# When the turned blocks of a sorted mixture-of-experts stage are made and taken out, and how SyncE reads its table of experts

## The edit

- The turns of segment 0 (coef, x, x) move from the end of the first pass into its last three units, between gate and up and the down projection. The other turns get one table, `TURN_AT`, which gives each a unit of a segment's opening double or of the second pass, at the same place within the unit. None is left behind a segment's loop.
- ScalarE and VectorE take out a turned block before their other work of that unit (ScalarE just after its silu); they took it last.
- SyncE stores the weights of segment s + 1 inside the opening double of segment s, and the rows of segment 2 ahead of the weights of segment 1. The last two coefficient loads of the first pass move behind the reading of the segment lengths and the third pair's load; one coefficient load of the second pass moves behind the first loads of the scattered rows.
- SyncE's doubles 1 to 3 of a segment are unrolled as nested ifs; the loop begins at 4. The table holds one word per expert in place of two experts packed in a word.
- The splits of two resident weight sets move from VectorE in segment 0 to GpSimd in segment 1.

```diff
-        turns = [("coef", 0), ("x", 0, 0), ("x", 0, 1), ("coef", 1)]
-        for s in range(NS):
-            if s + 1 < NS:
-                turns += [("x", s + 1, 0), ("x", s + 1, 1)]
-            if s + 2 < NS:
-                turns += [("coef", s + 2)]
-            if s > 0:
-                turns += [("y", s - 1, 0), ("y", s - 1, 1)]
-        turns += [("y", NS - 1, 0), ("y", NS - 1, 1)]
+        TURN_AT = ({0: ("coef", 1), 1: ("x", 1, 0), 2: ("coef", 2), 3: ("x", 1, 1)},
+                   {0: ("x", 2, 0), 1: ("coef", 3), 2: ("x", 2, 1), 3: ("y", 0, 0)},
+                   {0: ("x", 3, 0), 1: ("y", 0, 1), 2: ("x", 3, 1), 3: ("y", 1, 0)},
+                   {0: ("y", 1, 1), 3: ("y", 2, 0)},
+                   {0: ("y", 2, 1), 2: ("y", 3, 0), 3: ("y", 3, 1)})
+        turns = [("coef", 0), ("x", 0, 0), ("x", 0, 1)] + [what for at in TURN_AT for what in at.values()]
...
+        TURN_0 = {N1 - 3: ("coef", 0), N1 - 2: ("x", 0, 0), N1 - 1: ("x", 0, 1)}
...
             def experts(k):
-                both = sp.value_load(order[0:1, k:k + 1], min_val=0, max_val=NE * NE - 1)
-                return [sp.snap(both % NE, min_val=0, max_val=NE - 1), sp.snap(both // NE, min_val=0, max_val=NE - 1)]
+                return [sp.value_load(order[0:1, PAIR * k + m:PAIR * k + m + 1], min_val=0, max_val=NE - 1)
+                        for m in range(PAIR)]
...
-            for a in range(5, n_uses_1):
+            for a in range(5, n_uses_1 - 2):
                 coefs_of_use(a)
+            sp.wait_ge(depth_ready, 1)
+            first, doubles = segments(sp)
...
             load_gate_up(third, 0)
+            for a in range(n_uses_1 - 2, n_uses_1):
+                coefs_of_use(a)
             sp.wait_ge(rows_out, 16 * NT)
...
                     load_gate_up(odd, 1)
+                    if isinstance(i, int) and i == 0 and s + 1 < NS:
+                        store_coefs(s + 1)
                     sp.wait_ge(wd_l_ready, n - (N1 + 2))
...
-                if s + 1 < NS and s > 0:
-                    store_coefs(s + 1)
...
-                with sp.If(doubles[s] > 1):
-                    double(1, sp.snap(n0 + 4, min_val=N1 + 4, max_val=N1 + 4 * 80))
-                    later_doubles(sp, n0, doubles[s], lambda n, i: double(i, n), 2)
+                def nested(i):
+                    with sp.If(doubles[s] > i):
+                        double(i, sp.snap(n0 + 4 * i, min_val=N1 + 4, max_val=N1 + 4 * 80))
+                        if i < 3:
+                            nested(i + 1)
+                        else:
+                            later_doubles(sp, n0, doubles[s], lambda n, i: double(i, n), 4)
+                nested(1)
...
@@ tensor
                 gate_up(n, set_of(p)[0], whole, columns(s, b), n % 4)
+                if n in TURN_0:
+                    turn_at(TURN_0[n])
                 if n >= LAG:
                     o, ob, op = first_units[n - LAG]
                     down(n - LAG, set_of(op)[1], (n - LAG) % 4, ob, o if op is None else None)
-                if n == N1 - 2:
-                    turn_segment_coefs(0)
-                elif n == N1 - 1:
-                    turn_segment(0, 0)
             pe.wait_ge(depth_ready, 1)
             first, doubles = segments(pe)
-            turn_segment(0, 1)
-            turn_segment_coefs(1)
...
                 gate_up(n, GU[0], moving, at[0], 0)
+                extra(0)
                 down(n - 3, before[0], 1, 1)
-                extra(0)
...
                 later_doubles(pe, first[s], doubles[s], lambda n, i: later(n, s))
-                if s > 0:
-                    turn_sorted_sums(s - 1, 1)
...
@@ vector
             def double(n, s, extra, opens=False):
                 for u in range(4):
+                    extra(u)
...
                     else:
                         low_gate_up(n + (u - 1), u // 2)
-                    extra(u)
```

More of the change, by code:

```diff
@@ L207, in recurrent_block_kernel @@
         place = sb("place", [P, 2 * NE])
-        order = sb("order", [1, 2 * NPAIR], I32)
+        order = sb("order", [1, 3 * NPAIR], I32)
         level = sb("level", [P, NT])
@@ L590, in store_coefs @@
                                  ).then_inc(coef_s_out, 16)
-            sp.wait_ge(depth_ready, 1)
-            first, doubles = segments(sp)
             def experts_at(k):
-                at = sp.snap(k, min_val=PA, max_val=NPAIR)
-                both = sp.value_load(order[0:1, bass.ds(at, 1)], min_val=0, max_val=NE * NE - 1)
-                return [sp.snap(both % NE, min_val=0, max_val=NE - 1), sp.snap(both // NE, min_val=0, max_val=NE - 1)]
+                return [sp.value_load(order[0:1, bass.ds(k * PAIR + m, 1)], min_val=0, max_val=NE - 1)
+                        for m in range(PAIR)]
             def pair_behind(s, i):
@@ L627, in _ @@
             load_s_coefs(0, 1, 1)
+            load_rows(2)
             store_coefs(1)
             load_row_coefs(3)
-            load_rows(2)
             def segment(s):
@@ L698, in store @@
                 sp.dma_start(out_rows[:, block_columns(k)], res[k % 4]).then_inc(res_out[k % 4], 16)
-            for p in range(3, min(8, N2 // 2)):
+            for p in range(3, N2 // 2 - 1):
                 later_b_coefs(p)
@@ L705, in _ @@
                 sp.dma_start(moe_back[:, block_columns(k)], moe_rows[:, block_columns(k)]).then_inc(moe_in[k // 2], 16)
[L706 to L709, removed]
+                if k == 1:
+                    later_b_coefs(N2 // 2 - 1)
             for k in range(NB):
@@ L968, in totals, with turn_at @@
                   .then_inc(totals_ready, 1)
+            def turn_at(what):
+                kind, *of = what
+                if kind == "coef":
+                    turn_segment_coefs(*of)
+                elif kind == "x":
+                    turn_segment(*of)
+                elif kind == "y":
+                    turn_sorted_sums(*of)
+                elif kind == "add":
+                    turn_moe(*of)
+                else:
+                    turn_back(*of)
             whole = (xh, xl)
@@ L1011, in double @@
                 gate_up(n + 1, GU[0], moving, at[1], 1)
+                extra(1)
                 if before is RING:
@@ L1014, in double @@
                 down(n - 2, before[1], 2, 0)
-                extra(1)
                 pe.wait_ge(gu_l_ready, n - (N1 - 4))
                 gate_up(n + 2, GU[1], moving, at[0], 2)
+                extra(2)
                 down(n - 1, before[2], 3, 1)
-                extra(2)
                 gate_up(n + 3, GU[1], moving, at[1], 3)
+                extra(3)
                 pe.wait_ge(wd_l_ready, n - (N1 - 2))
@@ L1025, in double @@
                     pe.matmul(y_bank(1), zero_w[:, :], xs_h[s % 2][:, at[0]], start=True, stop=True)
-                extra(3)
             RING = (WD[0], WD[1], WD[1])
@@ L1031, in later @@
                 double(n, s, RING, lambda u: None)
[L1033 to L1037, removed]
             def segment(s):
                 def extra(u):
[L1041 to L1046, removed]
+                    if u in TURN_AT[s]:
+                        turn_at(TURN_AT[s][u])
                 last_of_first = tuple(set_of(p)[1] for _, _, p in first_units[-LAG:])
@@ L1061, in _ @@
                 gate_up(end + u, set_of(p)[0], whole, columns(s, b), u % 4)
+                if u in TURN_AT[NS]:
+                    turn_at(TURN_AT[NS][u])
                 if u < LAG:
@@ L1068, in _ @@
                     down(end + (u - LAG), set_of(op)[1], (u - LAG) % 4, ob, 2 * NS + o if op == SECOND[o][0] else None)
-                if u in (3, 4):
-                    turn_sorted_sums(NS - 1, u - 3)
-                elif u in AT_UNIT:
+                if u in AT_UNIT:
                     turn_at(AT_UNIT[u])
@@ L1251, in high_segment, with turned @@
                 act.activation(xs_h[s % 2][:, b * BLK:(b + 1) * BLK], misc, ACT.Copy).then_inc(xs_h_ready, 1)
+            def turned(what):
+                kind, *of = what
+                if kind == "coef":
+                    copy_segment_coefs(*of)
+                elif kind == "x":
+                    high_segment(*of)
             for n in range(N1):
@@ L1261, in _ @@
                 silu(n, b)
+                if n in TURN_0:
+                    turned(TURN_0[n])
                 if n == 1:
@@ L1284, in _ @@
             first, doubles = segments(act)
[L1285 to L1288, removed]
             def double(n, s, extra, sums, opens=False):
@@ L1316, in double @@
                 sums(1)
+                extra(3)
                 high(n + 2, 2)
                 split_gate_up(n + 2, 1)
-                extra(3)
             def segment(s):
                 def extra(u):
[L1323 to L1326, removed]
+                    if u in TURN_AT[s]:
+                        turned(TURN_AT[s][u])
                 double(first[s], s, extra, lambda b: keep_sums(NS + s - 1, b, first[s] + (b - 2)), True)
-                if s == 0:
+                if s == 1:
```

(34 more changed lines are left out.)

## What the kernel has to compute

```python
x = L0_attn_x                      # 16 x 256 tokens, 128 wide
xn = layernorm(x)
s = attn(xn)                       # spectral filter, 24 code bits, corrected and projected back
g = silu(ffn(xn))
return x + s * g

# ffn: 64 experts in 8 groups (4 groups taken, then 8 experts), width 64, and one shared expert
topk_idx, topk_w = route(xn)
coef = zeros((T, E)).at[arange(T)[:, None], topk_idx].add(topk_w)
gate = einsum('th,ehi->tei', xn, Wg)
up   = einsum('th,ehi->tei', xn, Wu)
h = silu(gate) * up * coef[:, :, None]
ffn = einsum('tei,eih->th', h, Wd) + silu(xn @ SWg) * (xn @ SWu) @ SWd
```

## The kernel as it stood

| | us |
|---|---|
| median of three runs | 364.62 (364.48 to 366.72) |
| the profiled execution | 364.94 |
| its span in the trace | 363.1 |
| busy: TensorE / VectorE | 285.6 (79%) / 276.3 (76%) |
| busy: ScalarE / GpSimd | 186.0 (51%) / 181.5 (50%) |

### Profiler output for the unedited kernel

The page is one execution under the profiler, slowest core; times in us unless marked ns, Lnnn a source line. Parts: engine busy times, 40 slices in busy tenths (PEclk is TensorE's granted clock), DMA queues, the critical chain, the costliest instruction groups (busy, mean ns, idle before and its releaser), DMA issues.

```text
span 363.1 us, 5794 instructions
## 1 busy us (share of the span) xinstructions
PE 285.6 (79%) x1252; PEld 226.4 (62%) x1253; DVE 276.3 (76%) x694; ACT 186.0 (51%) x371; POOL 181.5 (50%) x182
## 2 busy tenths in 40 slices
PE   0485937929778999997888398969898997998872
PEld 0384935617656888885666286647676775886751
DVE  5999999992799897966378375857586866887783
ACT  1556362823425656655577064636466663655431
POOL 2145539400136777714244238563855555776643
PEclk9966555987988999999899889998999998999997
DMA  7300000113353964673844534449545440357314
GB/s 246 116 0 2 1 1 0 26 33 60 97 151 109 261 185 140 194 195 89 239 164 120 168 96 145 144 134 255 185 156 159 158 161 29 107 171 226 122 65 168
DMA packets 40341, 46.09 MB, mean 127 GB/s; under 512 B 12016, under 2 KB 30448, under 8 KB 40304
## 3 DMA queue, kind: packets, MB, share of 16 engines
q1 hardware_dynamic: 37744, 40.39, 37.9%
q0 software_dynamic: 2560, 5.31, 4.7%
HBM read 36.14 MB, written 9.54 MB: 126 GB/s over the span
## 4 chain that ended last, share of the span: by engine, by line
PE 32%; DVE 26%; issue 13%; DMA 9%; POOL 8%; SPq 7%; ACT 2%; POOLq 1%; DVEq 0%; ACTq 0%
PE gu_ps L721 7%; PE gu_ps L723 6%; PE gu_ps L722 6%; POOL sgc_all L1833 5%; DMA sfc<-coef_by_rank_sorted 4%; PE y_ps L721 3%; PE y_ps L722 3%; PE y_ps L723 3%; DMA raw_gu<-in_wgu 2%; SPq L518 2%; DVE work L1498 2%; POOL moe_rows L1867 2%; SPq L523 2%; ACT sg_all L1227 2%; DMA xc<-moe_rows 1%
## 5 line engine op out<-in xcount | busy, mean ns | idle before, releaser
L1537 DVE TENSOR_TENSOR y_ps<-y_ps,sgc_all 128x512 f32<-128x512 f32 x84 | 58.6, 698 | 44.1 <-POOL sgc_all L1833 39.3
L1227 ACT ACTIVATE sg_all<-gu_ps 128x512 f32<-128x512 f32 x92 | 54.9, 597 | 51.6 <-PE gu_ps L723 43.3
L1833 POOL TENSOR_TENSOR sgc_all<-sg_all,sfc 128x512 f32<-128x512 f32 x40 | 52.1, 1308 | 53.4 <-ACT sg_all L1227 38.0
L1233 ACT ACTIVATE hh_all<-y_ps 128x512 fp32r<-128x512 f32 x92 | 55.0, 597 | 33.4 <-DVE y_ps L1537 31.7
L1545 DVE TENSOR_TENSOR hl_all<-y_ps,hh_all 128x512 fp32r<-128x512 f32 x92 | 62.6, 680 | 0.0
L1867 POOL DMA_INDIRECT moe_rows<-xc,ids x32 | 32.1, 1003 | 18.4 <-issue 11.0
L1852 POOL DMA_INDIRECT rows_sorted<-xc,pos x32 | 32.6, 1019 | 9.6 <-issue 9.6
L721 PE MATMUL gu_ps<-xs_h,gu_l 128*128 128x512 f32 x44 | 20.3, 460 | 8.4 <-ACT sg_all L1227 7.6
L1833 POOL TENSOR_TENSOR sgc_all<-sg_all,cb_a 128x512 f32<-128x512 f32 x14 | 18.1, 1290 | 17.1 <-ACT sg_all L1227 15.4
L1541 DVE TENSOR_TENSOR sgc_all<-sg_all,cb_a 128x512 f32<-128x512 f32 x26 | 17.9, 688 | 4.0 <-ACT sg_all L1227 3.4
L1826 POOL TENSOR_TENSOR wa_l<-raw_a,wa_h 128x384 fp32r<-128x384 f32 x3 | 3.8, 1279 | 33.5 <-ACT wa_h L1209 33.5
(11 more groups left out here) (290 smaller groups left out, 799.8 us busy)
## 6 DMA issues: line engine op xcount, KB each, us to landing
sfc<-coef_by_rank_sorted SPq DMA_DIRECT2D x22, 512.0 KB, 4.1
cb_a<-coef_by_expert SPq DMA_DIRECT2D x40, 256.0 KB, 3.9
raw_gu<-in_wgu SPq DMA_DIRECT2D x48, 64.0 KB
xc<-rows_sorted SPq DMA_DIRECT2D x4, 528.0 KB, 6.0
x_sb<-in_x SPq DMA_DIRECT2D x8, 256.0 KB, 5.0
xc<-moe_rows SPq DMA_DIRECT2D x8, 256.0 KB, 5.3
out_y<-sfc SPq DMA_DIRECT2D x8, 256.0 KB, 2.0
raw_wd<-in_wd SPq DMA_DIRECT2D x44, 32.0 KB
```

Of the source, the lines that this page charges most:

```text
L1227: act.activation(sg[b], g_bank, ACT.Silu).then_inc(silu_ready, 1)
L1233: act.activation(hh[q], u_bank(q), ACT.Copy).then_inc(hh_ready, 1)
L1537: dve.tensor_tensor(u_bank(q), u_bank(q), by, ALU.mult).then_inc(h_ready, 1)
L1833: pool.tensor_tensor(sgc[b], sg[b], cb[:, b * BLK:(b + 1) * BLK], ALU.mult).then_inc(sgc_ready, 1)
```

## On the chip

The edit cost 1.3% of the run time.

The kernel after takes 366.12 us (median of 20 executions, 362.89 to 375.9), the kernel before 364.39 us (20, 360.43 to 370.37). The ratio is 1.0126, with a 95% interval of 1.0092 to 1.0160: slower by about 4.6 us, where 13 us less was forecast. The two profiled executions took 364.37 us after and 364.94 us before, so their traces are read for where the time lies and not for the total.

A forecast was written before the change was run, and what follows sets the result against it. TensorE, busy most of the sorted stage, could win only its idle time at the segment seams. Terms of 3.5, 6, 2 and 1.5 us summed to 13 us, 364.6 - 13 = 351.6; predicted 351.5 us, 8 in 10 between 344 and 359.

The forecast's parts named there:

- The turns at the end of the first pass: End of first pass: TensorE's waits of 0.62, 1.53 and 1.50 us vanish once turns lie between units; 3.5 us saved.
- The 6.33 us wait of the last turn of segment 0's sums: At 206.53 us, TensorE's wait for VectorE behind a late weight load goes with SyncE's earlier store; 6 us saved.
- both terms: The 3.5 us for segment 0's turns and the 6 us for the wait at 206.53 us, taken together.
- the chain of late loads at the opening of segment 3: TensorE's 3.70 us wait behind SyncE's loop and table reads; unrolling and single words shorten it, 2 us saved.
- 1.5 us more for the second pass's start and the steady doubles: Second pass's start and steady doubles: 1.5 us saved, estimated from the rest of segment 3's opening wait.
- The warning of waits for GpSimd: Some of the 13 us may return as waits for GpSimd, whose scatters meet denser units; no size given.
- The way to the other side: Turns in nearly every unit: TensorE waits for VectorE, 1 us at about 16 turns; about 372 us; slower by over 1%: 0.04.
- The sum: Whole kernel: the savings add to 13 us, 364.6 - 13 = 351.6 us.

## Afterwards

### Why the prediction was wrong

The forecast was 351.5 us, 13 us less; the kernel became 1.26% slower (1.0092 to 1.0160). **The main cause is the table of experts with two words per pair.** SyncE reads it twice per double (two pairs of experts on the two blocks of a segment), and each second word costs it another read. With that undone alone the changed kernel took 356.12 us, 0.986 (0.980 to 0.992) of the time before; put alone into the old kernel it made the ratio 1.036 (1.016 to 1.056; medians 365.11 and 372.72 us). Both directions agree, and the traces have the step: in SyncE's loop the time from one load's issue to the next, across one lookup, went from 0.92 to 1.52 us, and SyncE's period per double in the longest segment from 9.1 to 9.5 us with one word to 10.2 to 10.3 us with two.

Step by step (segments are counted 0 to 3):

- *The turns at the end of the first pass, 3.5 us.* Right, and a little small: segment 0 begins 3.4 us sooner (171.43 instead of 174.80 us), although the first pass itself ran 1.3 us later there in this execution (the third unit from its end begins at 163.86 instead of 162.60 us). From that unit on 4.6 us are saved.
- *The 6.33 us wait of the last turn of segment 0's sums, 6 us.* Right at the seam only. Segment 2 begins at 197.46 instead of 207.30 us, 9.8 us ahead by both terms, where 9.5 had been put down. But the wait had come from a late weight load, and a late load was still there: ScalarE waited 5.00 us for it where it had waited 5.18, and TensorE stood 3.62 us inside the opening of segment 2. At the end of that segment 5.5 us of the lead were left (234.10 instead of 239.55 us). The store of weights that had held SyncE up before was moved, as forecast; in its place SyncE now stood 3.62 us where it passed over the unrolled doubles of segment 1. With SyncE's loop put back TensorE's longest wait in that opening was 1.32 us.
- *"Unrolling and single words shorten" the chain of late loads at the opening of segment 3, 2 us, and 1.5 us more for the second pass's start and the steady doubles.* This is the step that failed, and its sign was wrong. The forecast took single words for the cheaper form without pricing a read. The trace before had the price: a word read appears in SyncE's queue as 0.28 and 0.17 us, and the whole lookup with its arithmetic fits into 0.98 us between two issues. Two words saved the arithmetic and doubled the dearer part. At the opening of segment 3 the wait was 4.03 us where it had been 3.70. Segment 3, six doubles long, grew by 4.3 us (64.8 to 69.1 us); with the two words alone in the old kernel it grew by 7.9 us (to 72.7 us), and with one word in the changed kernel by 1.6 us (to 66.4 us).
- *Where it showed.* TensorE's waits for ScalarE's silu doubled (7.6 to 15.8 us), with single ones of 3.62 and 4.03 us. ScalarE stood before these two at gate and up loads that SyncE had issued late.
- *The warning of waits for GpSimd* did not come true: in segment 3 SyncE waited 3.0 us in all for GpSimd after, 2.9 us before, and TensorE not at all.
- *The way to the other side was the wrong one.* It was that TensorE would wait for VectorE at turns packed into the units. After the change TensorE waits for no turned block there; and with SyncE's program put back while the turns stayed, the kernel took 0.998 (0.993 to 1.004) of the time before, not more. The right rival was in the diff: whatever lengthens SyncE's chain lengthens the doubles of a long segment.
- *Unrolling* made no difference that could be shown in the time: 1.012 with the loop against 1.013 without it, and 0.988 against 0.986 with one word per pair. In the traces it wins and loses: with two words a double of segment 3 takes 9.6 to 9.9 us unrolled and 10.2 us with the loop put back, but where segment 1 ends and three unrolled doubles are passed over, SyncE's next load is issued 4.0 us after the issue before it, 0.8 us with the loop.
- *The sum.* Even with the words mended, 5 us were won (1.4% of 364) and not 13. A lead of 9.8 us at one seam is an upper bound, since a late load can show again behind the seam. With one word the second pass began 6.8 us ahead, in the slowest of ten executions, in which TensorE also stood 3.59 us at the start of segment 1 with nothing that the profile shows it to wait for. How the 5 us divide between the turns and SyncE's earlier stores is not settled: SyncE's new program without the turns gave 0.990 (0.985 to 0.995), the turns without it 0.998 (0.993 to 1.004). With the turns and one word in both, SyncE's new program took 356.12 us and its old one 359.36 us. So more of the gain seems to be SyncE's.

### What to carry to other kernels

An engine that only issues transfers has a period of its own; add up its issues, reads and register steps per iteration. If that comes near the iteration's time, an instruction added there lengthens every iteration: here 1.2 us of lookup per double made the double about 1.0 us longer. Price a rewrite of such code by the rows for each instruction: a read from a table can cost more than the arithmetic that it saves. A wait removed at a seam is won only if what caused it is gone: here the turn no longer waited, and the same late load stopped TensorE a few microseconds further on.

### What the runs showed of the hardware

A table word that SyncE reads into a register takes 0.57 us from one read to the next (221.61 to 222.18 us), as long as the issue of a whole load (0.57 us). The remainder and quotient that it replaced were much cheaper: a lookup of two words took 0.47 us more than one of a packed word in unrolled code (1.32 against 0.85 us) and 0.60 us more in the loop (1.52 against 0.92 us), so leaving out the arithmetic gave back at most about 0.1 us (an estimate from these differences and the 0.57 us). The Trainium skill, "DMA: Bandwidth & Descriptors", section "Latency and other measured facts", puts the floor of a `tensor_load` at about 600 ns; the measured step lies close to it, though no run here shows that it is the same instruction.

Leaving unrolled code is not free. In the chain of waits after, where segment 1 has one double and SyncE passes over the unrolled rest:

```profile
192.31 0.06 SPq L675
192.37 3.62 issue
```

SyncE stands for 3.62 us with nothing that the profile shows it to wait for. The two issues around this place, in the kernel after and then with the loop put back:

```profile
191.63 0.57 SPq L576 DMA_DIRECT2D xc<-rows_sorted  x1
196.17 0.61 SPq L525 DMA_DIRECT2D sfc<-coef_by_rank_sorted  x1
```

```profile
189.86 0.57 SPq L576 DMA_DIRECT2D xc<-rows_sorted  x1
191.21 0.61 SPq L525 DMA_DIRECT2D sfc<-coef_by_rank_sorted  x1
```

From the end of the first to the start of the second it is 3.97 us over three unrolled doubles and 0.78 us with the loop; with one word per pair 3.47 and 0.77 us. The page's queue of instruction transfers has 30 packets after, 26 before and 27 with the loop put back.

The Trainium skill, "Runtime: NRT & Kernel Launch", section "Instruction fetch mechanics", says that a taken branch whose target lies outside the present window forces a fetch before execution goes on. The gap fits that; that a fetch is what fills it, no run here shows. The same section of the Trainium skill gives this as one reason why kernels prefer full unrolling, which the times here do not bear out for segments of one to six doubles.
